# A two-layer block on eight cores: layer two's inputs turned by VectorE and DMA instead of TensorE, and its products reordered

### Which function is being tuned?

```python
def reference(x, ...):                       # x: (8, 4096, 1024) float32
    x = x + attn(_layernorm(x))              # layer one
    x = x + ffn(_layernorm(x))               # layer two
    return x

def attn(x):                                 # a state-space layer and a gated FFN of 2736
    u = rmsnorm(x)
    hs = scan(h = lam * h + u @ B_w.T)
    x = x + hs @ C_w.T + D_skip * u
    z = rmsnorm(x)
    return x + (silu(z @ w1.T) * (z @ w3.T)) @ w2.T

def bitlinear(x, w, b):                      # rows rounded to 8 bits, weights to -1, 0, 1
    xq = act_quant(rmsnorm(x))
    wq = weight_quant(w)                     # scale: the mean of |w|
    return xq @ wq.T + b

def ffn(x):                                  # 1024 -> 4096 -> 1024
    return bitlinear(gelu(bitlinear(x, w1, b1)), w2, b2)
```

### What does the change do?

- Layer two's rows (`XR`) are transposed in squares by VectorE into `XB` (`squares_x`) and moved to `XQT` by 16 DMAs a block (`move_x`, issued by SyncE). TensorE's `turn_x` and VectorE's `copy_x` are gone.
- The 16 moves of the activation are issued by two queues: 8 by SyncE, 8 by ScalarE behind its work on the block. `HQT` has three buffers.
- TensorE's order is `up(0)`, `up(1)`, then `up(i+2)`, `dn(i)`. The second product's PSUM has two buffers.
- The first weights of layer two (`f1q`) are loaded by GpSimd's queue in 16 DMAs, not by SyncE's in 8. In the last tile the 13 ternary pieces all lie within the gate and value products; before, 7 lay behind them.
- For the third tile SyncE issues both stores before both loads, VectorE takes the statistics of that tile before the peak and the rounding of the first tile, GpSimd takes its scales in the same order, and ScalarE centres the first tile's halves two steps later.

```diff
@@ TensorE
-            down(t, 1, 0)
-            if last:
-                turn_x(0)
-            down(t, 1, 1)
+            for h in range(2):
+                down(t, 1, h)
...
-                q.wait_ge(v_xt, i + 1)
+                q.wait_ge(d_xt[i % 2], 256 * (i // 2 + 1))
...
-                    mm = e.matmul(PS6[n % 4][:], XQT[i % 2][:, c, :],
+                    mm = e.matmul(PS6[n % 4][:], XQT[i % 2][:, c // 2, :, c % 2],
...
-                if (i, g) in TURN_X:
-                    turn_x(i + 1)
...
-        up(0)
+        for i in range(2):
+            up(i)
         for i in range(NB):
-            if i + 1 < NB:
-                up(i + 1)
+            if i + 2 < NB:
+                up(i + 2)
             dn(i)
@@ VectorE
-            if fs in (18, 20):
-                peak(0, (fs - 18) // 2)
-            if fs in (19, 21):
-                quant(0, (fs - 19) // 2)
         for b in range(2):
             stats(2, b)
+        for b in range(2):
+            peak(0, b)
+        for b in range(2):
+            quant(0, b)
...
+        def squares_x(i):
+            q.wait_ge(d_xr[i % 3], 16 * (i // 3 + 1))
             if i >= 2:
-                q.wait_ge(p_m6, 8 * (i - 1))
-            e.tensor_copy(out=XQT[i % 2][:], in_=chunks(PST)).then_inc(v_xt, 1)
+                q.wait_ge(d_xt[i % 2], 256 * (i // 2))
+            squares(XB[i % 2], XR[i % 3], v_xb2)
...
-    TERN = (2, 6, 9, 14, 15, 17)
+    TERN = {t: (2, 6, 9, 14, 15, 17) for t in range(NT)}
+    TERN[NT - 1] = (2, 4, 6, 8, 9, 10, 11, 12, 13, 14, 15, 16, 17)
...
-            tern(t, 7 if last else 3)
+            tern(t, 3)
+            if last:
+                for i in range(2):
+                    squares_x(i)
...
-                if (i, g - 1) in TURN_X:
-                    copy_x(i + 1)
+                if g == 3 and i + 2 < NB:
+                    squares_x(i + 2)
...
-        first(0)
-        quant_h(0)
-        squares_h(0)
+        for i in range(2):
+            first(i)
+            quant_h(i)
+            squares_h(i)
         for i in range(NB):
-            if i + 1 < NB:
-                first(i + 1)
+            if i + 2 < NB:
+                first(i + 2)
             skip_b(i)
-            if i + 1 < NB:
-                quant_h(i + 1)
-                squares_h(i + 1)
+            if i + 2 < NB:
+                quant_h(i + 2)
+                squares_h(i + 2)
             final(i)
@@ ScalarE
-            if fs in (16, 17):
-                centre(0, fs - 16)
+            if fs in (17, 19):
+                centre(0, (fs - 17) // 2)
...
+            q.wait_ge(v_hb, i + 1)
+            if i >= 3:
+                q.wait_ge(p_m7, 2 * (i - 2))
+            move(e, HQT[i % 3], HB, d_ht[1], range(2, 4))
@@ GpSimd
         for b in range(2):
+            stats_a(2, b)
+        for b in range(2):
             scale_e(0, b)
-        for b in range(2):
-            stats_a(2, b)
...
-            pieces(t, 7 if last else 3)
+            if last:
+                q.wait_ge(p_val, NG * NT)
+                for i in range(2):
+                    q.wait_ge(d_ts[i], 16 * (NPC // 4))
+                for g in range(8):
+                    for k in range(2):
+                        e.dma_start(out=f1q[:, k::2, g * 512:(g + 1) * 512],
+                                    in_=pairs(f1h)[:, :, k, g * 512:(g + 1) * 512]).then_inc(d_f1[g], 16)
+            pieces(t, 3)
             stats_e(t, 0)
@@ SyncE
+            if t == 1:
+                for b in range(2):
+                    store_xo(0, b)
+                for b in range(2):
+                    load_x(2, b)
...
+        def move_x(i):
+            q.wait_ge(v_xb2, i + 1)
+            if i >= 2:
+                q.wait_ge(p_m6, 8 * (i - 1))
+            move(e, XQT[i % 2], XB[i % 2], d_xt[i % 2], range(4))
...
-                for g in range(8):
-                    e.dma_start(out=f1q[:, :, g * 512:(g + 1) * 512],
-                                in_=rearr(f1h)[:, :, g * 512:(g + 1) * 512]).then_inc(d_f1[g], 16)
+                for i in range(2):
+                    move_x(i)
...
-        for i in range(NB):
-            if i + 3 < NB:
-                load_xr(i + 3)
-            if i + 2 < NB:
-                load_xo(i + 2)
-            if i + 1 < NB:
-                move_h(i + 1)
-            store_out(i)
+        for i in range(NB + 2):
+            if i < NB:
...
+                load_xo(i)
+                if i + 3 < NB:
+                    load_xr(i + 3)
+                if i + 2 < NB:
+                    move_x(i + 2)
+                if i == 0:
+                    store_xq(NT - 1, 1)
+                move_h(i)
+            if i >= 2:
+                store_out(i - 2)
```

More of the change, by code:

```diff
@@ L168, in build @@
     XR = [sbA(s2, "XR%d" % i, [128, D], BF16) for i in range(3)]
-    XQT = [sbA(s2, "XQT%d" % i, [128, NC, 128], BF16) for i in range(2)]
+    XB = [sbA(s2, "XB%d" % i, [128, D], BF16) for i in range(2)]
+    XQT = [sbA(s2, "XQT%d" % i, [128, D // 256, 128, 2], BF16) for i in range(2)]
     PRE = [sbA(s2, "PRE%d" % i, [128, 512], F32) for i in range(3)]
@@ L181, in build @@
     HB = sbA(s2, "HB", [128, F2], BF16)
-    HQT = [sbA(s2, "HQT%d" % i, [128, F2 // 256, 128, 2], BF16) for i in range(2)]
+    HQT = [sbA(s2, "HQT%d" % i, [128, F2 // 256, 128, 2], BF16) for i in range(3)]
     XO = [sbA(s2, "XO%d" % i, [128, D], F32) for i in range(3)]
@@ L188, in build @@
                                           ("p_tu", "p_tz", "v_ut", "a_ut", "a_zt", "v_zt")]
-    p_tx, v_xt = sem("p_tx"), sem("v_xt")
-    v_hb, d_ht = sem("v_hb"), sem("d_ht")
+    v_xb2, d_xt, v_hb, d_ht = sem("v_xb2"), [sem("d_xt%d" % i) for i in range(2)], sem("v_hb"), [sem("d_ht%d" % i) for i in range(2)]
     psG = [psA("psG%d" % i, [128, 512]) for i in range(3)]
@@ L196, in build @@
     inO = [psO[b][:, 0:512].bitcast(BF16) for b in range(2)]
-    PST = psO[0][:, 0:512].bitcast(BF16)
-    PS7 = [[psO[1][:, h * 512:(h + 1) * 512] for h in range(2)]] * 2
+    PS7 = [[psO[i][:, h * 512:(h + 1) * 512] for h in range(2)] for i in range(2)]
     PS6 = [psG[0], psG[1], psG[2], psBU]
@@ L259, in build @@
     P2_FIRST = min(P2)
-    TERN = (2, 6, 9, 14, 15, 17)
+    TERN = {t: (2, 6, 9, 14, 15, 17) for t in range(NT)}
+    TERN[NT - 1] = (2, 4, 6, 8, 9, 10, 11, 12, 13, 14, 15, 16, 17)
     SKIP = ((P2_FIRST, 2), (P2_FIRST, 6))
-    TURN_X = {(i, 5): i + 1 for i in range(NB - 1)}
     def gvs(t, fs):
@@ L285, in chunks, with move @@
         return ap.rearrange("p (c t) -> p c t", c=NC)
+    def move(e, dst, src, done, groups):
+        src = src[:].rearrange("p (c k m) -> p c k m", k=4, m=64)
+        dst = dst[:].rearrange("p c t e -> p c (t e)")
+        for a in groups:
+            for k in range(4):
+                e.dma_start(out=dst[32 * k:32 * (k + 1), :, 64 * a:64 * (a + 1)],
+                            in_=src[32 * a:32 * (a + 1), :, k, :]).then_inc(done, 16)
     def piece(ap, i):
@@ L323, in load_xr @@
             if i >= 3:
-                q.wait_ge(p_tx, i - 2)
+                q.wait_ge(v_xb2, i - 2)
             e.dma_start(out=XR[i % 3][:], in_=rows(xqh, i)).then_inc(d_xr[i % 3], 16)
@@ L336, in sync_prog @@
         for t in range(1, NT):
+            if t == 1:
[3 more added lines that the diff above has]
+                    load_x(2, b)
             for b in range(2):
-                store_xo(t - 1, b)
-                if t + 1 < NT:
+                if t > 1:
+                    store_xo(t - 1, b)
+                if 1 < t < NT - 1:
                     load_x(t + 1, b)
@@ L345, in sync_prog @@
                 q.wait_ge(p_val, NG * NT)
-                q.wait_ge(d_ts[0], 16 * (NPC // 4))
-                q.wait_ge(d_ts[1], 16 * (NPC // 4))
                 for i in range(3):
@@ L364, in move_h @@
             q.wait_ge(v_hb, i + 1)
-            if i >= 2:
-                q.wait_ge(p_m7, 2 * (i - 1))
-            move(HQT[i % 2], HB, d_ht)
+            if i >= 3:
+                q.wait_ge(p_m7, 2 * (i - 2))
+            move(e, HQT[i % 3], HB, d_ht[0], range(2))
         def store_out(i):
@@ L381, in sync_prog @@
         q.wait_ge(p_o, NB)
-        for i in range(2):
-            load_xo(i)
-        for b in range(2):
-            store_xq(NT - 1, b)
-        move_h(0)
-        for i in range(NB):
-            if i + 3 < NB:
-                load_xr(i + 3)
-            if i + 2 < NB:
-                load_xo(i + 2)
-            if i + 1 < NB:
-                move_h(i + 1)
-            store_out(i)
+        store_xq(NT - 1, 0)
+        for i in range(NB + 2):
+            if i < NB:
+                if i == 2:
+                    for b in range(2):
+                        q.wait_ge(d_xo[2 + b], 16 * (NT // 2))
+                load_xo(i)
[8 more added lines that the diff above has]
+                store_out(i - 2)
         for i in range(3):
@@ L543, in pool_prog @@
                     stats_z(t + 1, 1)
-                if fs in TERN and (t, fs) not in SKIP:
```

(60 more changed lines are left out.)

### Where does the old version spend its time?

How to read it: one execution, slowest core, us unless ns; L and a number is a source line. 1 busy time by engine, 2 the same in 40 slices (tenths; PEclk the granted TensorE clock), 3 DMA queues, 4 the chain that set the end, 5 groups by cost and what they waited for, 6 DMA issues and landing times.

```text
span 2065.4 us, 36809 instructions; the slowest of 8 cores (2053.3 to 2065.4 us)
## 1 busy us (share of the span) xinstructions
PE 1944.6 (94%) x12162; PEld 1161.8 (56%) x12162; DVE 1309.6 (63%) x1950; ACT 736.2 (36%) x1590; POOL 479.9 (23%) x915
## 2 busy tenths in 40 slices
PE   3897989998999999999997899999999999999997
PEld 2674766676666776677764344444444444444443
DVE  4425644455777777777874766666666666666663
ACT  3212555654222322233220443334443333443331
POOL 2002211112433444344542101111101111111110
PEclk9898999999999999999998999999999999999999
DMA  9932566444332333323337543333443333343332
GB/s 200 170 74 72 140 170 182 144 156 130 116 103 85 108 117 116 109 78 119 123 102 206 159 92 82 73 85 84 92 93 82 75 84 84 90 92 90 74 74 59
DMA packets 345277, 226.57 MB, mean 110 GB/s; under 512 B 280448, under 2 KB 289664, under 8 KB 343680
## 3 DMA queue, kind: packets, MB, share of 16 engines
q1 hardware_dynamic: 310464, 131.12, 24.1%
q0 software_dynamic: 16192, 59.52, 12.1%
q10 hardware_dynamic: 18432, 33.56, 5.8%
HBM read 157.82 MB, written 50.33 MB: 101 GB/s over the span
## 4 chain that ended last, share of the span: by engine, by line
PE 71%; DMA 12%; DVE 6%; issue 4%; POOL 4%; ACT 2%; SPq 1%; ACTq 0%; DVEq 0%; POOLq 0%
PE psO L982 21%; PE psG L820 20%; PE psG L965 15%; PE psBU L965 5%; PE psO L832 4%; DMA TQ<-f1T 2%; DMA w<-w13T 2%; DMA f2h<-TO 2%; DMA TQ<-f2T 2%; PE psO L789 1%; PE psBU L771 1%; PE psO L841 1%; DMA f1h<-TO 1%; PE psO L874 1%; SPq L318 1%
## 5 line engine op out<-in xcount | busy, mean ns | idle before, releaser
L820 PE MATMUL psG<-ZT,w 128*128 128x256 bf16 x5376 | 624.3, 277 | 32.0 <-DVE GV L1076 22.3
L820 PEld LDWEIGHTS psG<-ZT,w 128*128 128x128 bf16 x5376 | 527.8, 99 | 120.9 <-issue 47.1
L982 PE MATMUL psO<-f2q,HQT 128*128 128x512 fp8e4 x2048 | 449.1, 380 | 12.5 <-DMA HQT<-HB 12.5
L965 PE MATMUL psG<-f1q,XQT 128*128 128x512 fp8e4 x1536 | 351.6, 383 | 8.8 <-DVE XQT L1216 5.0
L982 PEld LDWEIGHTS psO<-f2q,HQT 128*128 128x128 bf16 x2048 | 200.7, 98 | 256.0 <-issue 15.9
L744 ACT ACTIVATE H<-PRE 128x512 f16<-128x512 f32 x256 | 161.1, 629 | 493.2 <-DVE PRE L1288 491.6
L832 PE MATMUL psO<-w2sb,GV 128*128 128x512 bf16 x1256 | 286.8, 381 | 0.0
L632 ACT ACTIVATE GS<-psG 128x256 bf16<-128x256 f32 x352 | 133.1, 381 | 412.7 <-PE psG L820 405.3
L1076 DVE TENSOR_TENSOR GV<-GS,psG 128x256 bf16<-128x256 bf16 x336 | 140.0, 417 | 182.4 <-ACT GS L632 175.8
L965 PEld LDWEIGHTS psG<-f1q,XQT 128*128 128x128 bf16 x1536 | 149.9, 99 | 186.7 <-issue 16.1
L1288 DVE SCALAR_TENSOR_TENSOR PRE<-psG,SC,B1T 128x512 f32<-128x512 f32 x192 | 144.0, 750 | 123.1 <-PE psG L965 123.1
(11 more groups left out here) (108 smaller groups left out, 1712.7 us busy)
## 6 DMA issues: line engine op xcount, KB each, us to landing
HQT<-HB SPq DMA_DIRECT2D x512, 64.0 KB, 2.1
X<-x SPq DMA_DIRECT2D x32, 512.0 KB, 4.8
xoh<-X SPq DMA_DIRECT2D x32, 512.0 KB, 4.5
TQ<-f1T ACTq DMA_DIRECT2D x64, 256.0 KB, 3.9
TQ<-f2T ACTq DMA_DIRECT2D x64, 256.0 KB, 3.5
TQ<-f1T POOLq DMA_DIRECT2D x64, 256.0 KB, 4.0
TQ<-f2T POOLq DMA_DIRECT2D x64, 256.0 KB, 3.8
XO<-xoh SPq DMA_DIRECT2D x32, 512.0 KB, 3.3
```

Of the source, the lines that this page charges most:

```text
L820: mm = e.matmul(psG[n % 3][0:fsz, k * TT:(k + 1) * TT], w13[:, at:at + fsz], ZT[:, c, :], start=(c == 0), stop=(c == NC - 1))
L965: mm = e.matmul(PS6[n % 4][:], XQT[i % 2][:, c, :], f1q[:, c, g * 512:(g + 1) * 512], start=(c == 0), stop=(c == NC - 1))
L982: mm = e.matmul(PS7[i % 2][h], HQT[i % 2][:, fc // 2, :, fc % 2], f2q[:, fc, h * 512:(h + 1) * 512], start=(fc == 0), stop=(fc == F2 // 12 ...
```

### What were the times without the change?

| | before |
|---|---|
| time, median of 3 runs | 2065.11 us (2064.22 to 2067.39) |
| profiled execution, its own time | 2066.91 us |
| its span, slowest core (core 3) | 2065.4 us |
| spans of the eight cores | 2053.3 to 2065.4 us |
| TensorE matmuls busy | 1944.6 us (94%) |
| VectorE busy | 1309.6 us (63%) |
| ScalarE busy | 736.2 us (36%) |
| GpSimd busy | 479.9 us (23%) |

### What was predicted before the run?

TensorE was taken as never idle in layer two's steady state. Savings of 14 + 12 + 6 + 13 = 45 us take 2065 to 2020 us, with 2007 to 2036 us in 8 cases of 10.

### Did it help?

The edit saved 1.3% of the run time.

| | before | after |
|---|---|---|
| time, median | 2065.11 us (2064.22 to 2067.39, 3 runs) | 2037.58 us (2035.65 to 2040.1, 4 runs) |
| ratio, 95% interval | | 0.9865 (0.9846 to 0.9885) |
| profiled execution, its own time | 2066.91 us | 2040.1 us |
| spans of the eight cores | 2053.3 to 2065.4 us | 2013.5 to 2038.5 us |

A forecast was written before the change was run, and what follows sets the result against it.

The forecast's parts named there:

- Steady blocks and the end: Layer two: about 30 blocks save 0.46 us each, 14 us; at its end, the last second product's wait, 12 us.
- The third tile: Layer one's third tile, where TensorE waits 10.0 us for its input: reordered work saves 6 us, loads hardly sooner.
- Between the layers: From layer one to two, TensorE's waits of 13.08 and 4.11 us: net 13 us saved, the least sure term.
- The first 32 moves can run under the last down product: Between the layers: with ternary pieces earlier, these moves fit under layer one's last product; part of the net 13 us.
- 8 to 12 us of new stalls: Start of layer two: three first products in a row outrun VectorE, which must round two blocks between them; 8 to 12 us.
- this risk: Layer two: eight moves on ScalarE delay activations, TensorE stalls 2 us in each of 30 blocks, about 2080 us; slower 0.04.

### Why was the prediction wrong?

The forecast was 2020 us (2007 to 2036), 45 us saved; 2037.58 us were measured, 27.5 us saved. The direction and three of the four terms were right. The term for the passage between the layers was not, and it accounts for nearly all of the difference. Its main cause: the moves of layer two's first rows share the DMA engines with the first weights, which the same change lets GpSimd load ahead of them, so TensorE waited 11.9 us for rows that were forecast to cost it nothing. The stages below are medians of the eight cores.

- **Steady blocks and the end: 14 + 12 us forecast, 24.9 us measured.** TensorE is the limit of layer two, so what leaves its order is saved whole: the eight transposes of a block cost 0.45 us (28.08 to 27.63 us), and the last second product no longer waits 10.0 us nor runs at a lower granted clock behind that wait (0.88 before, 1.00 after).
- **The third tile: 6 us forecast, 7.5 us measured.** TensorE's two waits there fell from 10.1 to 2.9 us, though its two loads start no sooner, as the forecast said. With the old order of that tile's loads, statistics, scales and centring put back alone the kernel took 2045.26 us, 8.1 us more by the ratios, so the gain is not lost again later.
- **Between the layers: 13 us saved forecast, 2.4 us lost measured** (8.5 saved up to the first product, 10.9 lost behind it). This is the step that failed, in two places.
  - *"The first 32 moves can run under the last down product"* (the last product of layer one). They could not, nor could the first 16, on which the first product waits. The same change moved the 4 MB load of the first weights to GpSimd's queue, where it starts 4 us ahead of the moves (1095.38 against 1099.17 us). From 1095 to 1126 us the DMA engines were busy 92% of the time, and the first 16 moves landed 15.6 us after their issue in the median, where 16 such moves in a quiet stretch took 1.8 us. So the old waits of 13.08 and 4.11 us gave way to a new one of 11.9 us. With six of the eight groups of weights loaded later, 1.2 us of that wait were left, and the first product came 20.9 us behind the last tile instead of 30.5.
  - *"8 to 12 us of new stalls."* The size was right (10.9 us), in part by luck, for the reason given covers less than half of it. VectorE must round two blocks between three first products; but ScalarE, which must issue its 8 moves of the activation first (6.16 us), took the next activation 5.7 us after VectorE had its input ready. With all 16 moves on SyncE the stretch from the first product to the first second product fell by 7.0 us, from 65.3 to 58.3 us, which leaves 3.9 us of new stalls, and the kernel took 2027.33 us. The forecast saw this risk only for the steady blocks, where it indeed costs nothing.

With most of the weights later and the moves on SyncE together the kernel took 2022.49 us, 40.0 us less than the kernel before by the cores' medians, of 45 forecast. So these two costs account for most of the shortfall. That run also brought forward two small scales of GpSimd's, whose share was not measured.

Two parts of the change were meant for the same wait, the last second product's wait for its moved input: moves from two queues, and first products two blocks ahead. They hinder each other. Four kernels, by the ratio to the kernel before:

| | moves from two queues | all moves from SyncE |
|---|---|---|
| first product two blocks ahead | 0.9865 (the change) | 0.9815 |
| first product one block ahead | 0.9845 | 0.9887 |

One block ahead, the second queue halves the issue of the moves (10.67 to 5.7 us) and cuts the last wait from 10.4 to 5.8 us. Two blocks ahead there is no such wait left to cut, and only the price of ScalarE's issues remains. The interval of the changed kernel overlaps those of its two neighbours in the table, so the signs there rest on the stages. From the first product of layer two to the end, which is equal work, it took 912.0 us in the change, 905.0 with SyncE alone, 908.6 one block ahead, and 915.8 with both undone; no core of one of these runs lies within the range of another.

The Trainium skill (Trainium Kernel Development and Optimization, Key Constraints) says that DMAs issued by SyncE, ScalarE and GpSimd run on the same 16 DMA engines and interleave, so that several issuers only save issue time. The traces agree: the weights on GpSimd's queue slowed SyncE's moves (15.6 us to land instead of 7.5 with most of the weights later), and two issuers shortened the issue (10.67 to 5.7 us) but not the landing (2.1 and 2.2 us).

What stays open: with most of the weights later the first 16 moves still took 7.5 us to land. How much of that is due to the quarter of the weights still ahead of them, and how much to the 2.5 MB of biases ahead of them in SyncE's own queue, no run tells.

### What carries over to other kernels?

When a transfer is moved to a free queue, look at what else moves data in that stretch: it takes its share from the transfer that ends the wait, so the small transfers that release the limiting engine go first and the bulk behind them. A DMA issue costs time in the order of the engine that issues it; take a second issuer only where the issue itself is on the path. Two remedies for one wait need not add up: test each alone, and read the stage where each pays.

### What was not expected of the hardware?

A move's issue hardly depends on its size. A move of the activation (64 KB: 32 partitions by 16 runs of 128 bytes) takes SyncE 0.66 us in a quiet stretch (16 in 10.61 or 10.67 us); a move of rows has a quarter of the bytes and runs, and takes 0.64 us (16 in 10.24 us). Load changes more: while 4 MB of weights and 2.5 MB of biases were loaded, single moves of rows took up to 3.5 us to issue, and they landed up to 19.3 us later instead of 1.8. Eight moves of the activation from ScalarE and eight from SyncE at the same time take 5.72 and 5.37 us, so the two issuers hardly slow each other.
